# Scores computed nine tiles ahead of the values instead of two to three, one sequence of steps for all groups, the query maxima spread by transposes

**Profile.** How to read it: one execution, slowest core, us unless ns; L and a number is a source line. 1 busy time by engine, 2 the same in 40 slices (tenths; PEclk the granted TensorE clock), 3 DMA queues, 4 the chain that set the end, 5 groups by cost and what they waited for, 6 DMA issues and landing times. The chain is left out here.

```text
span 4816.0 us, 215103 instructions
## 1 busy us (share of the span) xinstructions
PE 3308.5 (69%) x90020; PEld 2761.2 (57%) x90020; DVE 3129.4 (65%) x3712; ACT 2298.9 (48%) x2601; POOL 815.8 (17%) x1300
## 2 busy tenths in 40 slices
PE   4766645037778777677878767788877677777822
PEld 2333423036777776567777656777776567777722
DVE  4655532957777767777776677777676777676722
ACT  1112211235565555565655556655555655555610
POOL 0112232101111111121111111211111211111120
PEclk9887767568899999889999988999998889999966
DMA  5663112153333333333333333333333333333333
GB/s 97 155 166 94 54 50 94 46 173 106 105 99 100 100 100 101 106 97 98 98 97 101 100 104 105 101 100 100 99 104 101 97 101 96 98 102 104 86 108 113
DMA packets 570162, 488.27 MB, mean 101 GB/s; under 512 B 204598, under 2 KB 437295, under 8 KB 568837
## 3 DMA queue, kind: packets, MB, share of 16 engines
q1 hardware_dynamic: 525958, 449.27, 34.1%
q0 software_dynamic: 38912, 19.01, 1.6%
q10 hardware_dynamic: 4224, 4.19, 0.2%
HBM read 397.16 MB, written 77.23 MB: 99 GB/s over the span
## 5 line engine op out<-in xcount | busy, mean ns | idle before, releaser
L1267 DVE TENSOR_TENSOR mxr<-mxr,slots 128x1024 f32<-128x1024 f32 x896 | 1096.9, 1224 | 683.3 <-ACT slots L1188 667.2
L1188 ACT ACTIVATE slots<-spp 128x1024 f32<-128x1024 f32 x1024 | 1039.3, 1023 | 861.7 <-PE spp L981 856.4
L1192 ACT ACTIVATE slots<-slots 128x1024 f32<-128x1024 f32 x1024 | 1060.2, 1051 | 194.5 <-DVE slots L1278 189.9
L1278 DVE TENSOR_TENSOR slots<-slots,mb 128x1024 f32<-128x1024 f32 x960 | 1138.7, 1220 | 12.9 <-ACT slots L1188 12.9
L1248 POOL DMA_DIRECT2D relative_sums<-rsum x1024 | 576.7, 563 | 3116.3 <-DVE rsum L1299 2974.4
L981 PE MATMUL spp<-qst,kt 102*128 102x64 bf16 x16384 | 714.4, 198 | 423.6 <-DMA kt<-in_sel 220.7
L981 PEld LDWEIGHTS spp<-qst,kt 102*128 102x128 bf16 x16384 | 589.3, 101 | 561.1 <-issue 424.7
L990 PE MATMUL spp<-qbd,tks 128*128 128x64 f16 x23040 | 829.3, 196 | 45.2 <-issue 44.3
L1021 PE MATMUL ro<-tvs,slots 128*32 128x64 f32 x30720 | 618.3, 231 | 282.8 <-issue 166.5
L1029 PE MATMUL pvps<-slots,vt 128*17 128x128 f32 x16384 | 680.6, 291 | 184.4 <-issue 176.4
L990 PEld LDWEIGHTS spp<-qbd,tks 128*128 128x128 f16 x23040 | 772.3, 100 | 56.6 <-issue 55.2
(11 more groups left out here) (169 smaller groups left out, 2332.7 us busy)
## 6 DMA issues: line engine op xcount, KB each, us to landing
kt<-k_parts SPq DMA_DIRECT2D x1024, 192.0 KB
vt<-v_rows SPq DMA_DIRECT2D x1024, 68.0 KB, 2.3
qbd<-q_pair SPq DMA_DIRECT2D x128, 256.0 KB
kt<-in_sel SPq DMA_DIRECT2D x1024, 12.0 KB
relative_sums<-rsum POOLq DMA_DIRECT2D x1024, 4.0 KB, 2.2
v_rows<-vs SPq DMA_DIRECT2D x48, 272.0 KB, 3.6
q_parts<-part SPq DMA_DIRECT2D x96, 128.0 KB, 2.0
k_parts<-part SPq DMA_DIRECT2D x96, 128.0 KB, 2.0
```

The lines of the kernel that those rows point to most:

```text
L1188: nc.scalar.activation(slot(g2, SCORE[m]), spp[:, m % 2], ACT.Copy).then_inc(S["stored"], 1)
L1192: nc.scalar.activation(slot(g2, USE[m]), slot(g2, USE[m]), ACT.Exp).then_inc(S["prob"], 1)
L1267: nc.vector.tensor_tensor(mx[:], mx[:], slot(g2, SCORE[m]), ALU.max).then_inc(S["mxd"], 1)
L1278: nc.vector.tensor_tensor(tile, tile, mb[:], ALU.subtract).then_inc(S["sub"], 1)
```

**Old kernel.**

| what | value |
|---|---|
| time, median of three (lowest to highest) | 4816.64 us (4815.19 to 4833.71) |
| the profiled execution: its time, its span | 4817.72 us, 4816.0 us |
| busy in the span: PE, DVE, ACT, POOL | 3308.5 (69%), 3129.4 (65%), 2298.9 (48%), 815.8 us (17%) |
| 1010 to 4620 us (the attention): span, PE, DVE, ACT busy | 3610, 2752.73, 2574.87, 2119.71 us |
| the same stretch: granted clock, DMA share, DMA rate | 0.90, 0.37, 100 GB/s |
| 0 to 1010 us and 4620 to 4816 us: phases outside the attention | 1010 and 196 us |

**Computes.**

```python
Q = (x @ Wq.T + bq).reshape(B, L, H, dk).transpose(0, 2, 1, 3)   # K and V alike
rel_pos = jnp.arange(L)[None, :] - jnp.arange(L)[:, None] + (MAX_LEN - 1)
rel_k = relative_k[rel_pos]
rel_v = relative_v[rel_pos]
scores = jnp.einsum('bhld,bhrd->bhlr', Q, K) * scale
scores = scores + jnp.einsum('bhld,lrd->bhlr', Q, rel_k)
attn = jax.nn.softmax(scores, axis=-1)
out = jnp.einsum('bhlr,bhrd->bhld', attn, V)
out = out + jnp.einsum('bhlr,lrd->bhld', attn, rel_v)
...
x = x + s * g      # s: attention after its output projection, g: the gate
```

**Modification.** The last nine tiles in the order of use (before: three) now have a slot for each of two groups, 25 slots instead of 19. All groups run one sequence of 16 steps: in step j TensorE does the values of tile j and the scores of position j+9 in the sequence, which from j = 7 on belong to the group after next; the other engines follow it at fixed distances (subtraction four tiles ahead, exponentials three, keys loaded three positions ahead of their scores). The maxima of a group are turned and spread in step 8 to 9 of the 16, where before this came at the end of the body, and `mb` has one buffer for each of two groups. The spread is written as a transpose of a broadcast column instead of a matmul with the identity. ScalarE first copies the relative sums out of PSUM (`ros`), and VectorE sums them from there. Two tiles of `USE` are swapped, and the rows of the value table that repeat are loaded once. In the last phase three semaphores are merged into one.

```diff
@@ -38,8 +38,8 @@
 BAND, HI, LO = 0, 1, 2
 
 
-USE = [0, 3, 1, 4, 2, 5, -1, 6, -2, 7, -3, 8, 9, -4, -5, -6]
-NX = 3
+USE = [0, 3, 1, 4, 2, 5, -1, 6, -2, 7, -3, 8, -4, 9, -5, -6]
+NX = 9
 LAST = USE[-NX:]
 SCORE = LAST + USE[:-NX]
 BANDS = [k for k in USE if k < 3]
@@ -50,6 +50,7 @@
 SPAN = HIGHEST - LOWEST + 1
 TSW = SPAN - 7
 TVU = SPAN - P + 1
+TVA, TVB = 132, 510
 
 TERMS = 6
 PARTS = 3
@@ -57,6 +58,7 @@
 QROWS = TERMS * DK
 ROWS = QROWS + 2 * PARTS
 NK = 8
+KEY_LEAD, SUB_LEAD, EXP_LEAD = 3, 4, 3
 VP = 32
 K_PARTS = (0, 0, 0, 1, 1, 2)
 Q_PARTS = (0, 1, 2, 0, 1, 0)
@@ -938,13 +940,14 @@
     qbd = sb("qbd", [P, 2, 2, HH, P], FP16)
     qmask = sb("qmask", [P, W], FP16)
     tks = sb("tks", [P, 2, TSW], FP16)
-    tvs = sb("tvs", [P, TVU, DK])
+    tvs = sb("tvs", [P, TVA + TVU - TVB, DK])
     vt = sb("vt", [P, 4, HH, VW])
     mx = sb("mxr", [P, 2, 16, HH, 4])
-    mb = sb("mb", [P, 2, 16, HH, 4])
+    mb = sb("mb", [P, 2, 2, 16, HH, 4])
     mcol = sb("mcol", [P, 8])
     pvs = sb("pvs", [P, 2, P])
     pvt = sb("pvt", [P, 2 * P])
+    ros = sb("ros", [P, 8, 4, DK])
     rsum = sb("rsum", [P, 8, DK])
     cst = sb("cst6", [P, C_TRI])
     spp = ps("spp", [P, 2, 2, 16, HH, 4])
@@ -957,7 +960,7 @@
 
     S = {n: sem("f_" + n) for n in (
         "tables split k0 k1 k2 k3 q0 q1 qbd_load0 qbd_load1 qbd v0 v1 v2 v3 scored stored "
-        "mxd turned mcol mbp mb sub prob used rsum pvs pvq pvt outfree").split()}
+        "mxd turned mcol mbp mb sub prob used rsum rov pvs pvq pvt outfree").split()}
     otout = sem("f_otout")
 
     def slot(g2, k):
@@ -965,6 +968,14 @@
         if k in LAST:
             return slots[:, LAST.index(k) * 2 + g2]
         return slots[:, 2 * NX + USE.index(k)]
+
+    def table_column(u):
+
+        return u if u < P + 1 else u + (REL if u + 3 < TVB + 3 else 0) - TVB + TVA
+
+    def score_step(gg, j):
+
+        return (gg + 1, j + NX) if j + NX < NI else (gg + 2, j + NX - NI)
 
     def scores(pe, g, i, g2, m):
 
@@ -1008,7 +1019,7 @@
         pe.wait_ge(S[f"v{m % 4}"], START + (gg * 4 + m // 4 + 1) * 16)
         pe.wait_ge(S["prob"], START + gg * NI + m + 1)
         if m == 0:
-            pe.wait_ge(S["rsum"], START + gg * 4)
+            pe.wait_ge(S["rov"], START + gg)
             pe.wait_ge(S["pvs"], START + gg)
         prob = slot(g2, k)
 
@@ -1017,7 +1028,7 @@
                 for c in range(4):
 
                     l = 16 * q + 4 * c
-                    u0 = k * P - l - 3 - LOWEST
+                    u0 = table_column(k * P - l - 3 - LOWEST)
                     nc.tensor.matmul(ro[32 * c:32 * c + 32, q].rearrange("p j d -> p (j d)"),
                                      prob[:, q // 4, l % 64 // 4].rearrange("p h l -> p (h l)"),
                                      tvs[:, u0:u0 + 4, :].rearrange("p j d -> p (j d)"),
@@ -1046,8 +1057,7 @@
         for half in range(2):
             pe.wait_ge(S["mcol"], START + g * 2 + half + 1)
             for c in range(4 * half, 4 * half + 4):
-                last = nc.tensor.matmul(tps[:, c, :], mcol[:, c:c + 1].to_broadcast([P, P]), cst[:, C_ID:C_ID + P],
-                                        start=True, stop=True)
+                last = nc.tensor.transpose(tps[:, c, :], mcol[:, c:c + 1].to_broadcast([P, P]), cst[:, C_ID:C_ID + P])
             last.then_inc(S["mbp"], 1)
 
     def turn_sums(pe, gg, more):
...
-            sp.dma_start(tvs[:].rearrange("p u d -> p (u d)"), bass.AP(tv.tensor, 0, [[DK, P], [1, TVU * DK]])).then_inc(S["tables"], 16)
+            for lo, hi, at in ((0, TVA, 0), (TVB, TVU, TVA)):
+                sp.dma_start(tvs[:, at:at + hi - lo].rearrange("p u d -> p (u d)"),
+                             bass.AP(tv.tensor, lo * DK, [[DK, P], [1, (hi - lo) * DK]])).then_inc(S["tables"], 16)
...
+            def body(gg, g2, ahead):
+                for j in range(NI):
+                    if j == 0 and ahead == 2:
                         sp.wait_ge(S["scored"], START + (gg + 1) * NI)
                         load_q(gg + 2, g2)
-
...
+                    load_value(gg, gg % NI, j)
+                    p = j + NX + KEY_LEAD
+                    if ahead and p < NI:
+                        load_key(gg + 1, (gg + 1) % NI, p, START + (gg + 1) * NI + p + 1 - NK)
+                    elif ahead == 2:
+                        load_key(gg + 2, (gg + 2) % NI, p - NI, START + (gg + 2) * NI + p - NI + 1 - NK)
+
             load_q(0, 0)
...
+            for n in range(NI + NX + KEY_LEAD):
+                load_key(n // NI, n // NI, n % NI, START + n + 1 - NK if n >= NK else None)
+            over_groups(sp, body)
+
         @block.tensor
         def _(pe):
-            pe.wait_ge(S["tables"], START + 16 * 11)
+            pe.wait_ge(S["tables"], START + 16 * 12)
             pe.wait_ge(S["split"], START + 3)
 
+            def step(gg, g2, j, ahead):
+                g, m = score_step(gg, j)
+                if j + NX < NI and ahead:
+                    scores(pe, g, g % NI, 1 - g2, m)
+                elif j + NX >= NI and ahead == 2:
+                    scores(pe, g, g % NI, g2, m)
+
             def body(gg, g2, ahead):
-                i, g, j2 = gg % NI, gg + 1, 1 - g2
-                for m in range(0, NI - 4, 2):
-                    values(pe, gg, i, g2, m)
-                    values(pe, gg, i, g2, m + 1)
-                    if ahead:
-                        scores(pe, g, g % NI, j2, m + 2)
-                        scores(pe, g, g % NI, j2, m + 3)
-                values(pe, gg, i, g2, NI - 4)
-                if ahead:
-                    scores(pe, g, g % NI, j2, NI - 2)
-                    scores(pe, g, g % NI, j2, NI - 1)
-                values(pe, gg, i, g2, NI - 3)
-                if ahead:
-                    turn_max(pe, g)
-                values(pe, gg, i, g2, NI - 2)
-                if ahead:
-                    spread_max(pe, g)
-                if ahead == 2:
-
-                    scores(pe, gg + 2, (gg + 2) % NI, g2, 0)
-                values(pe, gg, i, g2, NI - 1)
-                if ahead == 2:
-                    scores(pe, gg + 2, (gg + 2) % NI, g2, 1)
+                for j in range(0, NI, 2):
+                    values(pe, gg, gg % NI, g2, j)
+                    values(pe, gg, gg % NI, g2, j + 1)
+                    if ahead and j == NI - NX + 1:
+                        turn_max(pe, gg + 1)
+                    step(gg, g2, j, ahead)
+                    step(gg, g2, j + 1, ahead)
+                    if ahead and j == NI - NX + 1:
+                        spread_max(pe, gg + 1)
                 turn_sums(pe, gg, ahead)
 
             for m in range(NI):
                 scores(pe, 0, 0, 0, m)
             turn_max(pe, 0)
             spread_max(pe, 0)
-            scores(pe, 1, 1, 1, 0)
-            scores(pe, 1, 1, 1, 1)
+            for m in range(NX):
+                scores(pe, 1, 1, 1, m)
             over_groups(pe, body)
 
         @block.scalar
         def _(act):
             def store_scores(g, g2, m, used):
                 act.wait_ge(S["scored"], START + g * NI + m + 1)
-                act.wait_ge(S["used"], START + used)
+                if used is not None:
+                    act.wait_ge(S["used"], START + used)
                 nc.scalar.activation(slot(g2, SCORE[m]), spp[:, m % 2], ACT.Copy).then_inc(S["stored"], 1)
 
             def exps(gg, g2, m):
                 act.wait_ge(S["sub"], START + gg * NI + m + 1)
                 nc.scalar.activation(slot(g2, USE[m]), slot(g2, USE[m]), ACT.Exp).then_inc(S["prob"], 1)
 
-            def max_out(g):
-                act.wait_ge(S["sub"], START + g * NI)
+            def max_out(g, g2):
+                if not isinstance(g, int) or g:
+                    act.wait_ge(S["sub"], START + (g - 1) * NI)
                 for half in range(2):
                     act.wait_ge(S["mbp"], START + g * 2 + half + 1)
-                    nc.scalar.activation(mb[:, half].rearrange("p b h l -> p (b h l)"),
+                    nc.scalar.activation(mb[:, g2, half].rearrange("p b h l -> p (b h l)"),
                                          tps[:, 4 * half:4 * half + 4].rearrange("p c l -> p (c l)"), ACT.Copy).then_inc(S["mb"], 1)
 
             def sums_out(gg):
                 act.wait_ge(S["used"], START + (gg + 1) * NI)
+                act.wait_ge(S["rsum"], START + gg * 4)
+                nc.scalar.activation(ros[:], ro[:], ACT.Copy).then_inc(S["rov"], 1)
                 act.wait_ge(S["pvq"], START + gg)
                 nc.scalar.activation(pvs[:], pvp[:], ACT.Copy).then_inc(S["pvs"], 1)
 
@@ -1209,33 +1202,29 @@
                 nc.scalar.activation(pvt[:], tps[:, 0:2].rearrange("p q l -> p (q l)"), ACT.Copy).then_inc(S["pvt"], 1)
 
             def body(gg, g2, ahead):
-                exps(gg, g2, 1)
-                for m in range(NI - NX):
-                    if m == 0:
-                        exps(gg, g2, 2)
-                        exps(gg, g2, 3)
-                    if m + 4 < NI - 1:
```

(112 more changed lines are left out.)

**After the run.** Faster: a run takes 4.6% less time than it did.

The changed kernel takes 4599.88 us (median; 4593.65 to 4614.2) against 4819.3 us beside it: 0.9544 of the time before, 95% interval 0.9514 to 0.9574. It is faster by some 219 us, and the forecast was 500 us faster, 4320 us.

What follows compares the result with a forecast made beforehand. No engine was taken as full; time was lost where attention groups meet. With 44 us of tiles plus some 3 us turning, 47.9 us a group, saving 7.9 us times 63, about 500 us: 4320 us, range 4210 to 4470 us.

Steps and rivals of the forecast that it cites:

- the 7.9 us: Attention phase: the saving claimed per group, 55.8 - 47.9 us, times 63 groups, about 500 us.
- the steady cadence: Attention phase, within a group: tiles follow at 2.76 us each, 16 x 2.76 = 44 us a group.
- the wait for data where groups meet: Between groups: all scores must be in before the maximum is known; TensorE waits 3.15 and 4.45 us, VectorE lacks maxima.
- the seam: The place where attention groups meet; said to empty engines, and no longer to do so after the change.
- 4.45 us: Where groups meet: one of two TensorE waits the forecast set beside seven subtractions in a row of 8.0 us.
- The 3.15 us: Where groups meet: the other TensorE wait the forecast set beside the seven subtractions in a row.
- the seven subtractions: Where groups meet: subtractions said to run in a row for 8.0 us while TensorE waits.
- a lead of nine tiles: Nine tiles of the next group's scores stored or under way at the mid-group maximum, so no engine empties.
- 3 us of turning: TensorE, each group: turning and spreading the maxima, some 3 us on top of the 44 us for tiles.
- the strongest danger: Attention tiles lengthen from 2.76 to 3.5 us under more work per step: group 56 us, kernel 4840 us.
- the spread as transposes: Spreading the maxima on TensorE by transposes; claimed small beside the saving of about 500 us.

**Why the prediction was wrong.**

The main cause: TensorE's loop holds two groups a round and jumps back 30 times, and each jump costs 8 to 10 us. The forecast had no such term: it took that time for a wait on data, which the new order would remove. In the trace of the changed kernel a group after a jump takes 57.1 us and one without 48.9 us, 8.2 us apart. Taking out 16 of the 30 jumps, in TensorE's program alone, brought the time from 0.9544 to 0.9217 of the kernel before (some 158 us), and taking out 24 brought 0.9084 (some 222 us).

**That all of the 7.9 us by which a group (55.8 us) exceeded the steady cadence (47.9 us) were the wait for data where groups meet, so that with the seam gone no engine is emptied there: the step that failed.** The kernel before already had the jumps. With 16 of them out it took some 123 us less, 7.7 us a jump, and that is 3.8 us of every group. The change left them in, so a group became 52.7 us, 3.1 us shorter, and not 47.9. Of TensorE's idle stretches over 0.5 us in 60 groups of the kernel before, 303 us had another engine or a transfer named as the cause, but 111 us of these were the waits at the 30 jumps. The waits for data were the other 192 us, 3.2 us a group; in the changed kernel 39 us are left.

**That TensorE waited 4.45 us there for exponentials: misread.** The forecast took one seam for all, and that one stood at a jump. The exponential of the first tile had ended at 2948.68 us and TensorE began at 2952.75 us, 2.05 us behind the landing of a packet of code. With the jump out, the same place had no such wait, and what came up was 3.03 us for the copies of the scores. The 3.15 us that the forecast counted beside it ended at 2946.89 us, before the seven subtractions began at 2948.87 us, and the profile names nothing that TensorE waited for there. So only the 4.45 us fell beside those subtractions.

**That the order of the steps was a limit where groups meet, and that a lead of nine tiles removes it: right.** Where no jump stands, TensorE's idle time at the start of a group fell from 3.7 to 0.9 us and the group from 54.4 to 48.9 us. ScalarE's wait for subtractions fell from 194.5 to 2.0 us in the whole phase. Groups with a jump became only 0.7 us shorter, 57.8 to 57.1 us: in the kernel before the pair of waits at the jump, 3.7 and 2.2 us in the mean, made up all of TensorE's idle time there (5.9 us), so there was no wait for data left to take away. The parts of the change (nine slots in place of three, the second buffer for the maxima, the copy of the relative sums) were not measured one by one.

**That the steady cadence, 16 x 2.76 us and 3 us of turning, gives 47.9 us a group: near for groups without a jump (48.9 us), wrong as a mean (52.7 us).**

**The sum with the missing term:** an estimate for the changed kernel without jumps is 4600 - 30 x 8.2 = 4354 us by the two kinds of group, or 4600 - 30 x 9.3 = 4321 us by the run with 24 out, near the forecast 4320 us. But the kernel before without jumps would by the same kind of estimate take 4819 - 30 x 7.7 = 4588 us, so that the new order is worth some 230 to 270 us and not 500. No run had all jumps out; the nearest, with 6 left, took 4399 us.

**That the strongest danger was a cadence that lengthens under more work in each step: not seen.** Groups without a jump ran at 48.9 us for 16 tiles, about 3.06 us a tile with everything in it, where 3.5 us would have eaten the gain.

**That the spread as transposes is small: right.** Put back to matmuls it changed the ratio by 0.0029, within the intervals.

Of the 8.2 us, idle time of TensorE's matmuls makes up 5.8 us (14.3 us in the mean in a group with a jump, 8.5 us in one without, the whole group counted). The rest fits the granted clock, which was at its lower level for 14.2 us of such a group and 4.0 us of another. The two were not separated by a run.

That it is the reloading of code, and not the loop's arithmetic, rests on three readings. The second wait falls inside straight code, after the same 29 matmuls at all 30 jumps. TensorE's instruction queue moved 48 packets of 16.4 KB less with 16 jumps fewer, 64 less with 24 fewer, and none less when only ScalarE and VectorE had longer rounds. And each of the two waits ends a short time behind the landing of such a packet, 1.9 to 2.9 us the first and 1.2 to 1.6 us the second. By the Trainium skill, page "Runtime: NRT & Kernel Launch", section "Instruction fetch mechanics", each engine's sequencer refills its instruction store in blocks of 16 KiB, and a taken branch whose target is not in the held window has to fetch it before execution goes on. The trace agrees for TensorE, with 14.07 MB in 859 packets and waits of 4.34 and 1.91 us behind one jump. The queue that moved more when ScalarE and VectorE had longer rounds has packets of 8.2 KB, half that block.

Late code costs time within the groups too. With 24 jumps out TensorE still had 328 idle stretches over 0.5 us with no releaser shown in 60 groups, 397 us together, of which the 6 jumps left make up 34 us. Every one of the 328 ended 1.2 to 1.9 us behind the landing of a packet of its instruction queue, where only 19% of all matmuls start. What a shorter program would gain from this was not tried.

What stays open: whether the jump costs more in the changed kernel. The runs give 9.9 us (within 1.6) and 9.3 us (within 1.0) there and 7.7 us (within 1.4) in the kernel before, and these intervals overlap.

**What to carry to other kernels.**

Before an overlap is priced by one seam of a looped kernel, compare the iterations that follow the loop's jump with those that do not: if they differ, a wait at the loop's top can be the jump, whatever releaser the profile names, and an edit that removes the wait for data leaves it. Writing the loop out over more iterations shows which it is. A body of thousands of TensorE instructions can be worth writing out over more iterations on that engine alone: here two more groups a round brought some 158 us, some 70% of the 219 us that reordering four engines brought. On ScalarE and VectorE the same edit gained nothing. Idle time that the profile calls "issue" and that comes back at one place of the program is a term of its own in the sum.

**What the runs showed of the hardware.**

A jump back in TensorE's program was followed by 4.34 us and, 29 matmuls later, 1.91 us without work, and each jump brought 2.7 to 3 packets of 16.4 KB more in TensorE's instruction queue. The granted clock stood at 0.50 in the 5 us behind that first wait and at 0.96 in the window from 5 to 10 us after the matmuls had begun again. The same jump cost the older kernel 7.7 us in the mean (123 us for 16), although the profile named exponentials as what TensorE waited for at that place. In straight code, too, TensorE's waits without a releaser ended 1.2 to 1.9 us behind the landing of a packet of code, 328 of 328 in the run with 6 jumps left.
